# Four gathers open at a time in place of eighteen, in a deformable convolution at the end of a sequence of layers

## The chip, the cores and the metric

One Trainium2 chip, all 8 cores. The time is the device time of the slowest core in microseconds, the median of 3 runs. Before: 1756.27 us (1751.56 to 1758.08).

## The reference, cut to what matters

Four layers follow each other on an image of 2 x 64 x 64 x 256 in float32: a triangle attention with a feed-forward part, two attentions over all pixels, and a deformable 3x3 convolution. Only the last is touched:

```python
off = _conv3x3_same(x, offset_w)
dy, dx, mask = off[..., :K], off[..., K:2 * K], sigmoid(off[..., 2 * K:])     # K = 9 taps
py, px = ii + ky + dy, jj + kx + dx
# four corners of every sampled point, each a row of 256 channels
val = gather(y0i, x0i) * (wy0 * wx0)[..., None] + gather(y0i, x1i) * (wy0 * wx1)[..., None] \
    + gather(y1i, x0i) * (wy1 * wx0)[..., None] + gather(y1i, x1i) * (wy1 * wx1)[..., None]
out = jnp.einsum('bhwkc,kcf->bhwf', val * mask[..., None], dcn_w.reshape(K, C, F))
out = relu((out - moving_mean) * (gamma * lax.rsqrt(moving_var + 0.001)) + beta)
```

## The kernel before

Each core makes 16 rows of one image (8 tiles of 128 pixels). Earlier stages store a table `corners` in DRAM, one row of 4 x 256 floats for each pixel: the four corners beside each other. In the last stage one gather per tile and tap, 72 in all, brings 128 rows of 4 KB (0.5 MB) into one of 18 slots of `pix` (2 tiles x 9 taps). ScalarE scales the first corner, VectorE adds the other three for three taps at a time, TensorE transposes the blend and multiplies it by the tap's weights. GpSimd issues gather n as soon as the blend of gather n - 18, which held the slot before, is done. Before the first tile and before the fifth it also waits for the plan of that half (`planned`). The stage is built a second time under the name `again`, for offsets that reach outside the core's window; the trace shows no instruction of it.

Of the kernel before, what the change touches and what calls it, by code (L numbers as in the profile page):

```python
# [57 lines left out]
def wait(eng, sem, count):  # L58

    if count > 0:  # L60
        eng.wait_ge(sem, count)
# [2030 lines left out]
TAPS = 9  # L2092
# [331 lines left out]
def deformable(nc, chip, ctx, name, corners, constants, place, weight, window_done, planned, out):  # L2424
# [10 lines left out]
    LAST = OWN_TILES - 1  # L2435
    ALL_TAPS = OWN_TILES * TAPS
    PS = 2
    FINISH_AT = 2
    def sb(tag, shape, dt=F32):
        return ctx.enter_context(nc.sbuf_tensor(f"{name}_{tag}", shape, dt))  # L2440

    w, shift = constants.w, constants.shift
    pix = sb("pix", [P, PS, TAPS, 4 * C])
    blend = sb("blend", [P, R, C])
    bT = sb("bT", [P, 2, KC, P])
    y = sb("y", [P, 2, C])

    gathered = [[chip.sem(f"gathered{u}_{t}") for t in range(TAPS)] for u in range(PS)]
    first_corner, blended, turned, bT_copied, multiplied, finished = chip.sems(
# [11 lines left out]
    def gpsimd(pool):  # L2461
        pool.wait_ge(*window_done)
        for s in range(OWN_TILES):
            if planned and s % PER_SPAN == 0:
                pool.wait_ge(planned, s // PER_SPAN + 1)
            for t in range(TAPS):
                wait(pool, blended, (s - PS) * TAPS + t + 1)
                nc.gpsimd.indirect_dma_start(pix[:, s % PS, t, :], None, table, bass.IndirectOffsetOnAxis(  # L2468
                    place[:, s, t:t + 1], 0)).then_inc(gathered[s % PS][t], 16)

    def vector(dve):
        for s in range(OWN_TILES):
            for t0 in range(0, TAPS, TOGETHER):
                taps = range(t0, t0 + TOGETHER)
                for t in taps:
                    dve.wait_ge(gathered[s % PS][t], 16 * (s // PS + 1))
                dve.wait_ge(first_corner, s * TAPS + t0 + TOGETHER)
# [11 lines left out]
    def scalar(act):  # L2489
        def first(n):  # L2490
            s, t = divmod(n, TAPS)
            act.wait_ge(gathered[s % PS][t], 16 * (s // PS + 1))
            wait(act, turned, n - R + 1)
            nc.scalar.activation(blend[:, n % R, :], pix[:, s % PS, t, 0:C], ACT.Copy,  # L2494
                                 scale=weight[:, s, t, 0:1]).then_inc(first_corner, 1)

        def finish(s):

            act.wait_ge(multiplied, TAPS * (s + 1))
            wait(act, stored[s % 2], 16 * (s // 2))  # L2500
            nc.scalar.activation(y[:, s % 2, :], psum[:, 4 + s % 2, 0:C], ACT.Relu).then_inc(finished, 1)
# [3 lines left out]
        for n in range(ALL_TAPS):  # L2505
# [5 lines left out]
            if n + R - 1 < ALL_TAPS:  # L2511
                first(n + R - 1)
            if t == FINISH_AT and s > 0:
                finish(s - 1)
        finish(LAST)

    def tensor(pe):
# [8 lines left out]
        for n in range(ALL_TAPS):  # L2526
# [11 lines left out]
            m.then_inc(multiplied, 1)  # L2538

    return Stage(sync, gpsimd, tensor, scalar, vector)  # L2540


def conv_sequence(nc, x, wq, wk, wv1, wv2, wo, w1, b1, w2, b2, g_agg, be_agg, g_out, be_out,
# [29 lines left out]
    with ExitStack() as ctx:  # L2573
# [20 lines left out]
        with nc.sbuf_tensor("x_pairs", [P, PREFETCH, 2, C], F32) as x_pairs:  # L2594
            with ExitStack() as kept:
                constants = WindowConstants(nc, kept, x2, x_pairs, dcn_constants, *projection)
                with nc.cleanup_on_exit():
                    fg_rows = fg.rearrange("d y x -> d (y x)")
                    attention(nc, chip, "attention1", range(NT), fg_rows[0:D], fg_rows[D:2 * D], pixels(h), pixels(x1), 1.0, gamma,
                              None, None, store_x2, clear_rest, constants, y=y, affine=(g_out, be_out), prefetch=constants.load_pairs)  # L2600
                with nc.cleanup_on_exit():
                    window_attention(nc, chip, constants, x2, y, store, offset_constants, dcn_constants, x3_early)
            window_done = corners_stored, 16 * store.corner_count(last)

            def finish_window(sp):
                store.corners(sp, last, y[:, last % 2], corners_stored)

            with nc.cleanup_on_exit(), ExitStack() as kept:
                sampling_stage, planned = sampling(nc, chip, kept, x3, offset_constants, place, weight, outside, finish_window, x_pairs)
                run(nc, sampling_stage, deformable(nc, chip, kept, "dcn", corners, dcn_constants, place, weight, window_done, planned, out))  # L2610

        with nc.If(nc.values_load(outside[0:1, 0:1], min_val=0, max_val=1)):
            with ExitStack() as rest:
                channel = ChannelAttention(nc, rest)
                with ExitStack() as kept:
                    projection_constants = ProjectionConstants(nc, kept, channel, *projection)
                    with nc.cleanup_on_exit():
                        project2(nc, chip, x2, projection_constants, channel, qkc, v)
                with nc.cleanup_on_exit():
                    attention(nc, chip, "rest", range(WINDOW // TILE_ROWS, NT), qkc[D:2 * D], qkc[0:D], v, x2, float(CR) ** -0.5,  # L2620
                              None, channel, qkc[2 * D:3 * D], corner_store(corners, None), y=y, y_free=window_done)
            with nc.cleanup_on_exit(), ExitStack() as kept:
                run(nc, deformable(nc, chip, kept, "again", corners, dcn_constants, place, weight, window_done, None, out))
# [46 lines left out]
```

## Time and profile before

| | before |
|---|---|
| time, median of 3 | 1756.27 us |
| profiled execution, time / span | 1755.58 / 1753.8 us (core 3, the slowest) |
| spans of cores 0 to 3 | 1750.7, 1749.3, 1744.8, 1753.8 us |
| spans of cores 4 to 7 | 1729.3, 1736.9, 1736.4, 1735.4 us |
| granted TensorE clock, median of each die | 0.950 and 0.958 |
| busy: PE / DVE / ACT / POOL | 91% / 69% / 52% / 41% of the span |
| gathers of the stage, software queue | 72 issued from 1598.0 to 1714.1 us |

PE is TensorE, DVE VectorE, ACT ScalarE, POOL GpSimd. The span runs from the first to the last instruction of a core. The shares are averages over many stages; the stage of the change fills the last 156 us of core 3.

### The profile page before, as it was taken

What the parts mean: (1) busy time and instruction counts of PE and PEld (TensorE: products, weight loads), DVE (VectorE), ACT (ScalarE), POOL (GpSimd) and SP (SyncE); (2) the same over time, 40 slices, a digit from 0 to 9 for tenths busy, and PEclk for the clock granted to TensorE, in tenths of its full rate; (3) what the DMA queues carried; (4) which work ended last, traced back from release to release, by engine and by line L of the source; (5) the groups of instructions that cost most, each with busy time, mean ns of one, the idle gap of its engine ahead of it and who ended that gap; (6) DMA issues with size and microseconds to landing.
All of it is one profiled execution on the core that took longest, in us unless ns stands there. A gap on an engine that the chain in (4) does not pass through costs nothing. (4 is left out here: it accounts for less than half of the span.)

```text
span 1753.8 us, 42590 instructions; the slowest of 8 cores (1729.3 to 1753.8 us)
## 1 busy us (share of the span) xinstructions
PE 1588.0 (91%) x17480; PEld 1396.6 (80%) x17480; DVE 1210.4 (69%) x1812; ACT 919.6 (52%) x2123; POOL 713.7 (41%) x315
## 2 busy tenths in 40 slices
PE   7996799999999999946999999999997999995677
PEld 6883588888888888834999999999996799882465
DVE  2337798888888888616876876786746776645575
ACT  4665245555555555544556556556566555552343
POOL 1002899888888898715121101101102311015550
PEclk9998799999999999986999999999999899996788
DMA  3336311111111111013910000001101303036992
GB/s 85 68 68 207 83 38 34 44 46 44 35 44 46 44 34 38 19 50 117 262 31 27 1 26 27 3 25 26 31 1 61 89 29 82 10 80 214 334 304 94
DMA packets 96706, 127.17 MB, mean 73 GB/s; under 512 B 19205, under 2 KB 78489, under 8 KB 96505
## 3 DMA queue, kind: packets, MB, share of 16 engines
q1 hardware_dynamic: 84617, 81.23, 16.9%
q0 software_dynamic: 11888, 43.13, 7.4%
q8 instruction: 142, 2.33, 0.5%
q14 instruction: 59, 0.48, 0.1%
HBM read 81.85 MB, written 42.47 MB: 71 GB/s over the span
## 5 line engine op out<-in xcount | busy, mean ns | idle before, releaser
L823 POOL TENSOR_TENSOR W_pool<-V,v 128x2048 f32<-128x2048 f32 x96 | 491.3, 5184 | 88.3 <-PE psum L556 58.9
L799 DVE TENSOR_TENSOR W<-V,psum 128x2048 f32<-128x2048 f32 x160 | 400.2, 2550 | 6.8 <-ACT v L679 6.5
L1081 PE MATMUL psum<-attention_V_hi,attention_e_hi 128*128 128x258 f32 x1024 | 293.8, 287 | 4.8 <-DVE layer_y L1218 4.0
L1085 PE MATMUL psum<-attention_V_hi,attention_e_lo 128*128 128x258 f32 x1024 | 290.0, 283 | 0.0
L1083 PE MATMUL psum<-attention_V_lo,attention_e_hi 128*128 128x256 f32 x1024 | 288.4, 282 | 0.0
L1261 DVE TENSOR_TENSOR attention_e_lo<-attention_e,attention_e_hi 128x512 fp32r<-128x512 f32 x256 | 186.0, 730 | 110.5 <-ACT attention_e_hi L1151 110.0
L1150 ACT ACTIVATE attention_e<-psum 128x512 f32<-128x512 f32 x256 | 153.0, 598 | 186.3 <-PE psum L1034 186.0
L1081 PEld LDWEIGHTS psum<-attention_V_hi,attention_e_hi 128*128 128x128 f32 x1024 | 194.5, 190 | 16.2 <-issue 6.0
L1083 PEld LDWEIGHTS psum<-attention_V_lo,attention_e_hi 128*128 128x128 f32 x1024 | 195.1, 191 | 9.8
L1085 PEld LDWEIGHTS psum<-attention_V_hi,attention_e_lo 128*128 128x128 f32 x1024 | 194.4, 190 | 0.0
L556 PE MATMUL psum<-W,att 128*32 128x256 f32 x2560 | 180.3, 402 | 5.0 <-DVE W L799 4.9
L1171 DVE TENSOR_REDUCE attention_tops<-psum 128x1 f32<-128x512 f32 x256 | 163.7, 685 | 26.6 <-PE psum L1016 26.2
L1307 POOL TENSOR_TENSOR attention_x_in<-attention_x_in,attention_gain_row 128x256 f32<-128x256 f32 x32 | 33.8, 1056 | 363.4 <-DVE attention_e_lo L1261 363.4
L1151 ACT ACTIVATE attention_e_hi<-psum 128x512 fp32r<-128x512 f32 x256 | 151.8, 593 | 0.0
L556 PEld LDWEIGHTS psum<-W,att 128*32 128x32 f32 x2560 | 129.1, 183 | 23.3 <-issue 14.1
L2481 DVE SCALAR_TENSOR_TENSOR dcn_blend<-dcn_pix,weight,dcn_blend 128x256 f32<-128x256 f32 x216 | 91.0, 480 | 44.6 <-ACT dcn_blend L2494 35.4
L744 ACT ACTIVATE o<-psum,inverse_sums 128x256 f32<-128x256 f32 x256 | 117.9, 536 | 6.8 <-PE psum L556 6.8
L2536 PE MATMUL psum<-dcn_w,dcn_bT 128*128 128x256 f32 x288 | 86.8, 430 | 34.2 <-issue 27.1
L665 ACT ACTIVATE OT<-psum 128x64 f32<-128x64 f32 x128 | 28.7, 224 | 162.0 <-PE psum L569 160.2
L556 PE MATMUL psum<-W_pool,att 128*32 128x256 f32 x1536 | 109.2, 390 | 4.7 <-POOL W_pool L823 4.7
L1034 PE MATMUL psum<-attention_Q,attention_K 98*128 98x512 f32 x256 | 102.6, 401 | 5.0 <-ACT attention_e_hi L1151 4.4
L1863 PE MATMUL psum<-window_V_hi,window_e_hi 128*128 128x258 f32 x352 | 102.3, 291 | 0.7 <-DVE window_e_lo L2050 0.3
(250 smaller groups left out, 3224.1 us busy)
## 6 DMA issues: line engine op xcount, KB each, us to landing
corners_dram<-attention_zeros SPq DMA_DIRECT2D x20, 512.0 KB, 17.4
e_dram<-S SPq DMA_DIRECT2D x16, 512.0 KB
att<-e_dram SPq DMA_DIRECT2D x64, 128.0 KB, 2.8
x_dram<-layer_y SPq DMA_DIRECT2D x10, 512.0 KB, 5.1
x_in<-in_x_dram SPq DMA_DIRECT2D x32, 128.0 KB, 2.0
x_in<-in_x_dram SPq DMA_DIRECT2D x64, 64.0 KB, 2.9
x_row<-in_x_dram SPq DMA_DIRECT2D x32, 128.0 KB, 2.1
x_dram<-xn SPq DMA_DIRECT2D x32, 128.0 KB, 2.0
```

Source lines behind the costliest of these rows:

```text
L556: m_ = nc.tensor.matmul(psum[32 * q:32 * q + QUAD * HEADS, SUMS[c % 2], g * C:(g + 1) * C], heads[:, :, c * LC + l], slot[:, l, :], start= ...
L744: m_ = nc.scalar.activation(o[:, n % 2, g * C:(g + 1) * C], psum[:, SUMS[n % 2], g * C:(g + 1) * C], ACT.Copy, scale=inverse[:, s, c, g:g ...
L799: nc.vector.tensor_tensor(W[:, w % WS], V2[:, c * LC:(c + 1) * LC, :], psum[:, V1[s % 2], None, a * C:(a + 1) * C].broadcast_to([P, LC, C] ...
L823: nc.gpsimd.tensor_tensor(W_pool[:, w % WP], V2[:, c * LC:(c + 1) * LC, :], v1[:, s % 2, a, None, :].broadcast_to([P, LC, C]), ALU.mult).t ...
L1034: nc.tensor.matmul(psum[:, 4 + k % 2, at], K[:, k * P:(k + 1) * P], Q[:, t % 2, at], start=True, stop=True).then_inc(scored, 1)
L1081: nc.tensor.matmul(psum[:, j, 0:C + 2], e_hi[:, k % RING, part], V_hi[:, k, :], start=first, stop=False)
L1083: nc.tensor.matmul(psum[:, j, 0:C], e_hi[:, k % RING, part], V_lo[:, k, :], start=False, stop=False)
L1085: m = nc.tensor.matmul(psum[:, j, 0:C + 2], e_lo[:, k % RING, part], V_hi[:, k, :], start=False, stop=final)
L1150: nc.scalar.activation(e[:, k % RING, at], psum[:, 4 + k % 2, at], ACT.Exp, scale=scale)
L1151: nc.scalar.activation(e_hi[:, k % RING, at], psum[:, 4 + k % 2, at], ACT.Exp, scale=scale).then_inc(raised, 1)
L1171: nc.vector.tensor_reduce(tops[:, j, c:c + 1], psum[:, bank, :], AX.X, ALU.max).then_inc(unit_free, 1)
L1261: nc.vector.tensor_tensor(e_lo[:, k % RING, at], e[:, k % RING, at], e_hi[:, k % RING, at].bitcast(F32), ALU.subtract).then_inc(split, 1)
```

## The change

GpSimd waits, before it issues gather n, until gather n - 4 has landed. The semaphore of each slot counts 16 for each landing, so the wait is for 16 times the number of tiles that have used it. The wait for the free slot stays. The slots, the gathers, their order and all work on the other engines stay as they are.

```diff
@@ deformable
     PS = 2
+    OPEN = 4
     FINISH_AT = 2
@@ gpsimd
             for t in range(TAPS):
                 wait(pool, blended, (s - PS) * TAPS + t + 1)
+                if s * TAPS + t >= OPEN:
+                    before, tap = divmod(s * TAPS + t - OPEN, TAPS)
+                    pool.wait_ge(gathered[before % PS][tap], 16 * (before // PS + 1))
                 nc.gpsimd.indirect_dma_start(pix[:, s % PS, t, :], None, table, bass.IndirectOffsetOnAxis(
                     place[:, s, t:t + 1], 0)).then_inc(gathered[s % PS][t], 16)
```

## Rows read from the trace of the kernel before

**Rows 1.** Busy time by stretch, core 3: us, busy by engine, clock, DMA share, GB/s.

```profile
core 3: us, PE busy (x) PEld busy (x) DVE busy (x) ACT busy (x) POOL busy (x), PEclk, DMA share, GB/s
...
1720.00:1722.00 2.00, 2.00 (x8) 1.60 (x7) 1.28 (x3) 0.71 (x3) 0.00 (x0) 0.60 0.08 33
...
1600.00:1720.00 120.00, 75.24 (x320) 59.05 (x321) 75.81 (x194) 44.82 (x116) 67.85 (x71) 0.76 0.95 320
```

**Rows 2.** Timeline of VectorE, core 3: start, us, then idle time before.

```profile
1636.01 3.97 DVE L2481 SCALAR_TENSOR_TENSOR dcn_blend<-dcn_pix,weight,dcn_blend 128x256 f32<-128x256 f32 x9 [13.12 <-ACT dcn_blend L2494]
1641.04 11.78 DVE L2481 SCALAR_TENSOR_TENSOR dcn_blend<-dcn_pix,weight,dcn_blend 128x256 f32<-128x256 f32 x27 [1.05 <-ACT dcn_blend L2494]
...
1724.92 15.64 DVE L2481 SCALAR_TENSOR_TENSOR dcn_blend<-dcn_pix,weight,dcn_blend 128x256 f32<-128x256 f32 x36 [0.25 <-ACT dcn_blend L2494]
```

**Rows 3.** Timelines of GpSimd and ScalarE, core 3, first and fourth gather.

```profile
1598.02 0.94 POOL L2468 DMA_INDIRECT dcn_pix<-corners_dram,place  x1 [11.69 <-DVEq L2418]
...
1601.64 0.96 POOL L2468 DMA_INDIRECT dcn_pix<-corners_dram,place  x1 [0.27 <-issue]
...
1602.81 0.51 ACT L2494 ACTIVATE dcn_blend<-dcn_pix,weight 128x256 f32<-128x256 f32 x1 [4.43 <-DMA dcn_pix<-corners_dram,place]
...
1609.56 0.51 ACT L2494 ACTIVATE dcn_blend<-dcn_pix,weight 128x256 f32<-128x256 f32 x1 [1.79 <-issue]
```

## The prediction

> In the deformable stage of core 3 the transfers set the pace. From 1600 to 1720 us the DMA is busy 0.95 of the time at 320 GB/s while TensorE works 75 of 120 us [rows 1]; the 72 gathers run from 1598 to 1720 us, about 1.65 us each (122 us over 72, less the first latency). After the last one TensorE still has some 25 us of queued taps [rows 1, 2], because landings come in bursts: VectorE starves for 13.1 us before 1636, then runs 27 operations in a row, and at the end 36 in a row from 1724.9 to 1740.6 [rows 2]. Core 4 gets the same gathers evenly.
>
> The change removes no work. It adds 68 waits on GpSimd, and keeps 4 of the 18 buffers in flight. Two effects lie on the path.
>
> Gain: if gathers land in order and evenly, the last triple alone remains after the last landing, not four. Three triples of 3.93 us (15.64 us over 36 operations, nine to a triple) are at most 12 us [rows 2].
>
> Loss: issue to landing sets the rate once four are open. The first gather took 4.8 us from its issue at 1598.02 to ScalarE's use at 1602.81, so four open could go at 1.2 us each; the fourth, issued at 1601.64 and used at 1609.56 with its neighbours under way, took 7.9 us, which is 2.0 us each [rows 3]. Between 1.65 and 2.0 I take a mean of 1.85: 68 times 0.2 us is 14 us lost. A lagging DMA engine is also less well hidden by four than by eighteen.
>
> The sum is 1756 - 12 + 14 = 1758 us. TensorE needs 1.08 us a tap at full clock, so it can follow either rate.
>
> The strongest way to the other side, faster: the bursts themselves come from eighteen open gathers contending, the rate stays 1.65 us, and the whole 12 us is kept, at 1744 us.
>
> Predicted 1758 us, range 1740 to 1785; faster by over 0.5% 0.33, within 0.5% 0.29, slower by over 0.5% 0.38.

## The result: 0.63% faster, and the four slower cores are the ones that gain

The changed kernel took 1745.63 us (median of 20 runs) against 1759.62 us for the kernel before, a ratio of 0.9937 (95% interval 0.9917 to 0.9957), so 11 us less by the ratio. The forecast was 1758 us, with no clear change either way. The medians are of all 20 executions; the ratios and intervals, here and below, leave out those in which one die ran at a clearly lower granted clock (5 of these 20).

The page of the changed kernel, slowest core (core 4), the span and the chain of work that ended last:

```profile
span 1743.1 us, 42643 instructions; the slowest of 8 cores (1735.1 to 1743.1 us)
PE 1599.2 (92%) x17480; PEld 1400.1 (80%) x17480; DVE 1214.7 (70%) x1812; ACT 920.1 (53%) x2123; POOL 716.5 (41%) x315
DMA 5%; PE 2%; issue 1%; DVE 1%; POOL 0%; DVEq 0%; ACT 0%; POOLq 0%; ACTq 0%
```

The end of the chain now runs through landings of gathers (DMA 5%), where it ran through TensorE (6%) before. Core 3, changed kernel: busy time by stretch, in the columns of [rows 1], and the last rows of VectorE's timeline, to set beside [rows 2].

```profile
core 3: us, PE busy (x) PEld busy (x) DVE busy (x) ACT busy (x) POOL busy (x), PEclk, DMA share, GB/s
1591.00:1718.00 127.00, 89.97 (x397) 66.43 (x398) 93.57 (x237) 55.02 (x142) 72.00 (x72) 0.91 0.92 304
1718.00:1720.00 2.00, 2.00 (x13) 1.77 (x12) 0.63 (x3) 1.11 (x4) 0.00 (x0) 1.00 0.01 4
...
1708.08 4.02 DVE L2485 SCALAR_TENSOR_TENSOR dcn_blend<-dcn_pix,weight,dcn_blend 128x256 f32<-128x256 f32 x9 [1.81 <-ACT dcn_blend L2498]
1714.04 3.98 DVE L2485 SCALAR_TENSOR_TENSOR dcn_blend<-dcn_pix,weight,dcn_blend 128x256 f32<-128x256 f32 x9 [1.94 <-ACT dcn_blend L2498]
1719.39 3.98 DVE L2485 SCALAR_TENSOR_TENSOR dcn_blend<-dcn_pix,weight,dcn_blend 128x256 f32<-128x256 f32 x9 [1.37 <-ACT dcn_blend L2498]
```

The transfers are a little slower than before (304 GB/s in this stretch, 320 in that of [rows 1]), but the last triple starts 1.4 us after the one ahead is done and VectorE ends at 1723.4 us. Before, it had 36 operations in a row left at 1724.9. From the first gather's issue to the end of the core, the stage took 156.1, 157.8, 148.5 and 155.8 us on cores 0 to 3 before (mean 154.6) and 145.4, 146.9, 147.0 and 145.8 us after (146.3). On cores 4 to 7 the mean went the other way, 142.9 to 146.2 us. In each of the 20 executions of the kernel before that count below, the slowest core is one of the first four.

The trace also holds each packet of the gathers, so the stage can be cut in two. On cores 0 to 3 the time from the first issue to the last packet grew from a mean of 122.9 to 127.2 us, and the time from the last packet to the end fell from 31.6 to 19.2 us. On cores 4 to 7 these are 123.7 and 126.7, and 19.3 and 19.5 us. So the gain is a backlog of 12.4 us that is gone after the last packet, on one die alone, less 4.3 us of slower transfers. TensorE's clock has no part in it: from VectorE's last blend to the end core 3 took 13 us in both kernels.

What ScalarE waited for in this stage, core 3, kernel before and then after (waiter, what it waited for: us in total, times, longest):

```profile
ACT dcn_bT L2509 <- DMA corners_dram<-attention_zeros: 32.4, 7, 13.3
ACT dcn_bT L2509 <- PE psum L2522: 29.8, 43, 3.6
ACT dcn_blend L2494 <- DMA dcn_pix<-corners_dram,place: 9.4, 5, 4.4
```

```profile
ACT dcn_blend L2498 <- DMA dcn_pix<-corners_dram,place: 70.5, 70, 4.0
ACT dcn_bT L2513 <- PE psum L2526: 4.3, 7, 0.7
```

This is the reading that the forecast missed. Before, on this core, ScalarE waited for landings for only 9.4 us. It lost its time ahead of bT, the copy of a transposed blend, which waits for two things only: TensorE's transpose of that tap and TensorE's product of two taps earlier. The row names as releaser a store of zeros that had ended long before; the profile found no better one. After the change nearly all of the waiting is for landings, as it already was on cores 4 to 7 before.

### The profile page after: what moved, and what is told of

Read it like the earlier page. It is cut to its first block and busy times, and to the rows that moved or that the text cites. A ratio compares the mean times of both kernels' runs of the same rounds, so it can differ in the third digit from the quotient of the medians.

```text
span 1743.1 us, 42643 instructions; the slowest of 8 cores (1735.1 to 1743.1 us)
## 1 busy us (share of the span) xinstructions
PE 1599.2 (92%) x17480; PEld 1400.1 (80%) x17480; DVE 1214.7 (70%) x1812; ACT 920.1 (53%) x2123; POOL 716.5 (41%) x315
## 5 line engine op out<-in xcount | busy, mean ns | idle before, releaser
L2540 PE MATMUL psum<-dcn_w,dcn_bT 128*128 128x256 f32 x288 | 93.9, 458 | 16.9 <-ACT dcn_bT L2513 16.8
```

Of the source, the lines that this page charges most:

```text
L2540: m = nc.tensor.matmul(psum[:, 4 + s % 2, 0:C], bT[:, n % 2, k, :], w[:, t, k, :], start=False, stop=(t == TAPS - 1 and k == KC - 1))
```

## The experiments

Two theories. Theory 1, the forecast's own: with eighteen open, gathers land late and in bursts, and the backlog is paid at the end. Theory 2, formed after the first four runs below: the gathers do land in time, but on cores 0 to 3 one engine's completion reaches the next engine many us late while many gathers are open.

### Sixteen open (open16)

```diff
-    OPEN = 4
+    OPEN = 16
```

> The same waits as in the changed kernel, but sixteen gathers may be open, so that they hardly ever hold. Theory 1 (many open gathers land in bursts on some cores, and the backlog that VectorE and TensorE have after the last landing is what the limit of four removes): as the kernel before, 1752 to 1760 us, ratio 0.997 to 1.003, with one die's stage some 10 us longer than the other's and VectorE idle for over 8 us in front of a burst. Rival (the gain comes from the waits themselves, another pace of GpSimd or of its descriptors, and not from how many are open): about 1745 us, ratio near 0.994.

Measured: two executions count, at 1759.5 and 1765.0 us, against a median of 1758.2 us for 20 of the kernel before beside it (1752.97 to 1778.56); they are too few for an interval. Core 3 has the old waits and core 4 the even ones:

```profile
core 3 of [0, 1, 2, 3, 4, 5, 6, 7], span 1757.7 us
ACT dcn_bT L2513 <- DMA corners_dram<-attention_zeros: 44.0, 6, 14.4
...
core 4 of [0, 1, 2, 3, 4, 5, 6, 7], span 1744.1 us
ACT dcn_blend L2498 <- DMA dcn_pix<-corners_dram,place: 69.8, 70, 4.2
```

So, as far as two executions show, the added waits by themselves give nothing; the number open does.

### Eight open (open8)

```diff
-    OPEN = 4
+    OPEN = 8
```

> Eight open in place of four. Theory 1: bursts can be at most eight gathers deep, so 2 to 3 triples of blend may be queued at the end: 1744 to 1750 us, ratio 0.993 to 0.997. Rival (it needs the very low number because fewer open requests make the transfers of all cores cheaper): between the two, about 1752 us, and a last landing that is earlier in the kernel with four than in this one.

Measured: ratio 1.0001 (0.9967 to 1.0035). Both expectations were wrong: eight is no half-way value, it gains nothing. In its profile, of an execution of 1774.5 us, the ScalarE gaps of over 2 us ahead of bT add up to 47.8, 59.6, 6.9 and 41.1 us on cores 0 to 3, and to 2.0 us at most on cores 4 to 7. Core 2, the one spared, ended at 1736.3 us, the other three of its die at 1752.6 to 1772.7.

### Four open for the last 27 gathers only (tail4)

```diff
-                if s * TAPS + t >= OPEN:
+                if s >= OWN_TILES - 3:
```

> The wait of the changed kernel for the last 27 of the 72 gathers only (tiles 5 to 7); the first 45 are issued as before. Theory 1: only the backlog after the last landing costs time, and a burst in the middle is made up for while the transfers go on, so nearly the whole gain stays: 1744 to 1749 us, ratio 0.993 to 0.996. Rival (bursts cost time wherever they fall, since GpSimd then issues late and the transfers pause, or a lag once begun goes on): half of the gain or less, 1751 to 1757 us.

Measured: ratio 0.9919 (0.9879 to 0.9960), 1747.73 us: the whole gain. VectorE, core 3:

```profile
1626.32 3.98 DVE L2485 SCALAR_TENSOR_TENSOR dcn_blend<-dcn_pix,weight,dcn_blend 128x256 f32<-128x256 f32 x9 [11.96 <-issue]
...
1652.87 50.73 DVE L2485 SCALAR_TENSOR_TENSOR dcn_blend<-dcn_pix,weight,dcn_blend 128x256 f32<-128x256 f32 x117 [1.09 <-ACT dcn_blend L2498]
1704.07 4.02 DVE L2485 SCALAR_TENSOR_TENSOR dcn_blend<-dcn_pix,weight,dcn_blend 128x256 f32<-128x256 f32 x9 [0.47 <-ACT dcn_blend L2498]
```

The gap of 12 us is there in the first half, and is then made up: 117 operations (39 taps) in 50.7 us, 1.30 us a tap, faster than the gathers come. A stall costs next to nothing if enough gathers follow it.

### Four open for the gathers ahead of those (head4)

```diff
-                if s * TAPS + t >= OPEN:
+                if OPEN <= s * TAPS + t < (OWN_TILES - 3) * TAPS:
```

> The other half: the wait for gathers 4 to 44 only, and the last 27 issued as before. Theory 1: eighteen are open again at the end, bursts come back on one die, and most of the gain is lost: 1751 to 1758 us. Rival (bursts start from the first eighteen gathers that are issued at one go, and a steady flow then keeps itself): the gain stays, about 1746 us.

Measured: ratio 1.0010 (0.9984 to 1.0037): no gain. VectorE, core 3:

```profile
1675.22 3.98 DVE L2485 SCALAR_TENSOR_TENSOR dcn_blend<-dcn_pix,weight,dcn_blend 128x256 f32<-128x256 f32 x9 [1.28 <-ACT dcn_blend L2498]
...
1696.12 3.98 DVE L2485 SCALAR_TENSOR_TENSOR dcn_blend<-dcn_pix,weight,dcn_blend 128x256 f32<-128x256 f32 x9 [11.82 <-issue]
1710.03 3.99 DVE L2485 SCALAR_TENSOR_TENSOR dcn_blend<-dcn_pix,weight,dcn_blend 128x256 f32<-128x256 f32 x9 [9.94 <-ACT dcn_blend L2498]
1714.90 27.30 DVE L2485 SCALAR_TENSOR_TENSOR dcn_blend<-dcn_pix,weight,dcn_blend 128x256 f32<-128x256 f32 x63 [0.89 <-ACT dcn_blend L2498]
```

Even until the limit is lifted, then gaps of 11.8 and 9.9 us and seven triples (63 operations) left at the end. These two runs show that stalls near the end are the ones that cost time, and that they come back once many gathers may be open again. Both theories allow that, so the last pair takes the landings away from the engines that compute.

### Engines that wait for no gather, eighteen and four open (apart18, apart4)

```diff
+    still = sb("still", [P, 4 * C])
@@ gpsimd; OPEN is 18 in the one kernel, 4 in the other
-                wait(pool, blended, (s - PS) * TAPS + t + 1)
                 if s * TAPS + t >= OPEN:
                     before, tap = divmod(s * TAPS + t - OPEN, TAPS)
                     pool.wait_ge(gathered[before % PS][tap], 16 * (before // PS + 1))
...
+        for s in range(OWN_TILES - PS, OWN_TILES):
+            for t in range(TAPS):
+                pool.wait_ge(gathered[s % PS][t], 16 * (s // PS + 1))
@@ vector
+        nc.vector.memset(still[:], 0.5).then_inc(set_still, 1)
...
-                for t in taps:
-                    dve.wait_ge(gathered[s % PS][t], 16 * (s // PS + 1))
...
-                            out=slot, in0=pix[:, s % PS, t, k * C:(k + 1) * C], scalar=weight[:, s, t, k:k + 1],
+                            out=slot, in0=still[:, k * C:(k + 1) * C], scalar=weight[:, s, t, k:k + 1],
@@ scalar
-            act.wait_ge(gathered[s % PS][t], 16 * (s // PS + 1))
+            if n == 0:
+                act.wait_ge(set_still, 1)
+            if planned and t == 0 and s % PER_SPAN == 0:
+                act.wait_ge(planned, s // PER_SPAN + 1)
...
-            nc.scalar.activation(blend[:, n % R, :], pix[:, s % PS, t, 0:C], ACT.Copy,
+            nc.scalar.activation(blend[:, n % R, :], still[:, 0:C], ACT.Copy,
```

> ScalarE and VectorE read one constant tile in place of the gathered pixels and wait for no gather; all 72 gathers are still made, eighteen open at a time, each waiting only for the landing of the one eighteen before. The blend leaves the gathered data out. Theory 2 (on one die the engines stand still with their inputs there: TensorE's signals to ScalarE come late while many gathers are open): the gaps of over 2 us ahead of the copies bT stay on the four cores of one die, 20 to 45 us in sum for a core, though nothing there waits for a landing, and the blends of these cores take over 115 us where the other die's take about 95. Theory 1 (the bursts are late landings): no such gap on any core, and the 72 blends go through in about 95 us on all eight (1.31 us for each on VectorE).

> The same with four gathers open at a time. Theory 2: with few open the signals come in time, so the gaps ahead of bT are gone or under 8 us in sum on every core, and the blends take about 95 us on all eight. Theory 1: as with eighteen, about 95 us and no gap. If the gaps stay here on one die, the number of open gathers is not what delays the signals, and both theories lack something.

Measured: eighteen open 1796.1 us (three executions, 1795.9 to 1797.0), four open 1737.5 us (one execution). Spans with eighteen open, then with four:

```profile
die 0 (median of its cores): 1791.2 us, clock 0.938
die 1 (median of its cores): 1732.3 us, clock 0.950
```

```profile
die 0 (median of its cores): 1730.7 us, clock 0.956
die 1 (median of its cores): 1734.5 us, clock 0.953
```

Core 3 with eighteen open, waits of ScalarE and a piece of the timeline around one gap:

```profile
ACT dcn_bT L2519 <- DMA corners_dram<-attention_zeros: 67.2, 4, 17.8
...
1615.04 0.38 ACT L2519 ACTIVATE dcn_bT<-psum 128x256 f32<-128x256 f32 x1 [6.09 <-issue]
...
1617.35 0.63 PE L2532 MATMUL psum<-ident,dcn_blend 128*128 128x128 f32 x2
...
1632.01 0.39 ACT L2519 ACTIVATE dcn_bT<-psum 128x256 f32<-128x256 f32 x1 [16.19 <-issue]
...
1632.45 2.07 PE L2546 MATMUL psum<-dcn_w,dcn_bT 128*128 128x256 f32 x4 [14.47 <-issue]
```

The difference arises in this stage alone: core 3 issued its first gather at 1594.0 us with eighteen open, against 1598.0 in the kernel before, and its mean granted clock over the first 1590 us was 0.97 in both. Nor were the transfers slower: from the first issue to the last packet they took 121.8 us in the mean of cores 0 to 3, and 123.7 us with four open.

TensorE's last transposes ahead of this copy began at 1617.35; ScalarE copied at 1632.01, TensorE multiplied at 1632.45, and nothing in between waited for a transfer.

Two rivals can be read off the same trace. Is it GpSimd's issuing that holds the others back? Its last issue on core 3 began at 1685.56 us, and ScalarE's next gap, of 15.84 us, came after it:

```profile
1685.56 0.93 POOL L2472 DMA_INDIRECT dcn_pix<-corners_dram,place  x1 [0.71 <-issue]
...
1702.37 0.38 ACT L2519 ACTIVATE dcn_bT<-psum 128x256 f32<-128x256 f32 x1 [15.84 <-DMA corners_dram<-attention_zeros]
```

Or do the engines wait for their own instructions, queued behind the gathers? The queues that bring instructions moved no packet on core 3 from 1613 to 1713 us, while gap after gap ended at 1632, 1650, 1667, 1686 and 1702 us. These are all the queues of that stretch:

```profile
q0 software_dynamic: 8907, 32.40, 96.5%
q1 hardware_dynamic: 123, 0.11, 0.3%
```

So what goes with the gaps is the gathers that are under way. With four open, the blends of core 3 pass in two unbroken rows:

```profile
1596.98 28.53 DVE L2488 SCALAR_TENSOR_TENSOR dcn_blend<-dcn_still,weight,dcn_blend 128x256 f32<-128x256 f32 x66 [1.46 <-ACT dcn_blend L2504]
1625.94 64.90 DVE L2488 SCALAR_TENSOR_TENSOR dcn_blend<-dcn_still,weight,dcn_blend 128x256 f32<-128x256 f32 x150 [0.43 <-issue]
```

The ScalarE gaps of over 2 us ahead of bT (the first copy of the stage left out) add up to 82 to 90 us on cores 0 to 3 with eighteen open (twice what was expected), and to none on cores 4 to 7, nor on any core with four open. Theory 1 falls: the engines stand still on one die with no landing to wait for. Of theory 2 only that much is shown. Whether the signal between two engines is late, or the end of the work before it, these runs do not tell apart.

## Why the prediction was wrong

The forecast was 1758 us, a gain of 12 set against a loss of 14. The kernel took 1745.6 us (0.9937 of the kernel before).

**Main cause of the gain.** On cores 0 to 3, and in the profiles of all these runs only there, the computing engines stand still for 2 to 18 us at a time where eight or more gathers may be open, and the trace names no work that they wait for. The last stalls leave a backlog of blends after the last landing, and those four cores set the time. With four open the stalls are gone, and the time from the last packet to the end of these cores fell from a mean of 31.6 to 19.2 us. The number that shows that late data is not the reason: with engines that read a constant tile and wait for no gather at all, the kernel with eighteen open gathers still took 1796.1 us, with 82 to 90 us of such gaps on each of the four cores; with four open it took 1737.5 us, with none.

**The bound of the stage: right, with one omission.** Transfers do set the pace while they last, at 304 to 320 GB/s on core 3 in both kernels. But the forecast took the stage for the same on all cores, with landings that only happened to be even on core 4. The two dies differed from the start: from the first gather to the end the deformable stage took a mean of 154.6 us on cores 0 to 3 and 142.9 us on cores 4 to 7.

**"Landings come in bursts": the step whose mechanism failed.** The forecast saw VectorE idle for 13.1 us and then run 27 operations in a row, and took this for late landings. The waits said otherwise: on core 3 ScalarE waited 9.4 us in all for gathers, and some 68 us ahead of its copies of the transposed blends out of PSUM, 32.4 of them put down to a transfer that had long ended. On core 4 it waited 62.7 us for gathers. A burst made by late data starts with a wait of the engine that reads the data; this one started with a wait for TensorE.

**The gain of 12 us: right in size, though not for the reason given.** The backlog after the last landing is what the limit removes, and the forecast had read its length off VectorE's row. On cores 0 to 3 the time after the last packet fell by 12.4 us in the mean. With the limit on the last 27 gathers alone the kernel kept the whole gain (0.9919 of the kernel before) while stalls of 12 us stayed in the first half; with the limit on the earlier ones alone it kept none (1.0010).

**The loss of 14 us: the term of the sum that failed.** From the first issue to the last packet the transfers took 4.3 us longer on cores 0 to 3 and 3.0 us longer on cores 4 to 7. The net is 8.2 us less of stage on cores 0 to 3; the kernel gained some 11 us, since its time is that of the slowest core, and the four stages, 148.5 to 157.8 us before, now lie within 145.4 to 147.0. The forecast had put four open gathers at 1.85 us each, half way to the 2.0 us read from the fourth gather, which had taken 7.9 us from issue to use. It measured 1.75 us each on core 4 (71 gathers from 1598.8 to 1722.9), against 1.67 before. The fourth gather was a poor witness: it ran on one of the stalling cores with others issued right behind it, its row puts ScalarE's idle time down to "issue" and not to a landing, and in the changed kernel the same gather of that core took 5.7 us from issue to use (1594.59 to 1600.27). The view of transfers shows a better figure. Core 4, issues of the gathers with their median from issue to landing, before and after:

```profile
dcn_pix<-corners_dram,place POOLq DMA_INDIRECT x72, 19.9
```

```profile
dcn_pix<-corners_dram,place POOLq DMA_INDIRECT x72, 6.3
```

6.3 us over four is 1.58 us, under the 1.67 us at which they came anyway, so most of the 19.9 us had been time behind other gathers. At 1.75 us each, four take 7.0 us: an estimate of 0.7 us lies between a landing and the issue that waited for it, which would account for the slower rate. The Trainium skill, "DMA: Bandwidth & Descriptors", section "Anatomy of one DMA — SWDGE (gpsimd) path", gives a fit for one transfer from GpSimd of 2.0 us plus the bytes over 436e3; for 0.5 MB that is an estimate of 3.2 us. Here the first gather was in use 4.8 us after its issue began, 0.94 us of it GpSimd's own, so the measured time is longer than that fit.

**The other way that the forecast named**, 1744 us with the transfers at their old rate and bursts made by eighteen gathers contending, came out at nearly the right number and had half the reason: many open gathers do the harm, but not by landing late, and the rate did fall. That the number fits is in part luck: it left out the 4.3 us of slower transfers.

**"Eighteen hide a lagging DMA engine better than four": not seen.** Cores 4 to 7, which have no stalls, lost 3.3 us of stage in the mean, 3.0 of them before the last packet, about what the slower rate gives. No run here takes a lagging DMA engine by itself.

## What to carry to other kernels

Before a gap is put down to late data, look at which engine's wait comes first and whether that wait is for the data. Compare a slow core with one of the other die in the same stage: the kind of wait, not only its length, tells late data from a stall of another kind. And if transfers bound a stage, keep open only as many as the rate needs. Here that was four of 0.5 MB, where issue to landing divided by the number open was just under the time of one transfer. Many more made the transfers 3 to 4 us faster over the stage and left a backlog of 12 us on half of the cores; eight were no better than eighteen. Other numbers were not tried.

## What the runs showed of the hardware that was not expected

- Open gathers stall computing engines that wait for none of them, on cores 0 to 3 alone: single gaps up to 17.8 us in the kernel that reads a constant tile. It is not graded: with up to eight open there were 41 to 60 us of gaps on three of four cores and 6.9 us on the fourth, with up to eighteen 36 to 41 us on each, with four none.
- It is not TensorE alone. In the kernel with the limit on the last 27 gathers, VectorE's three steps of one triple on core 3, between which it waits only for its own writes to be done (`drain`), started at 1605.44, 1608.71 and 1613.07 us, at 1.28 us of work each:

```profile
1605.44 1.28 DVE L2485 SCALAR_TENSOR_TENSOR dcn_blend<-dcn_pix,weight,dcn_blend 128x256 f32<-128x256 f32 x3 [0.25 <-issue]
1608.71 1.28 DVE L2485 SCALAR_TENSOR_TENSOR dcn_blend<-dcn_pix,weight,dcn_blend 128x256 f32<-128x256 f32 x3 [1.99 <-issue]
1613.07 1.28 DVE L2485 SCALAR_TENSOR_TENSOR dcn_blend<-dcn_pix,weight,dcn_blend 128x256 f32<-128x256 f32 x3 [3.09 <-issue]
```

- The same four cores also lack events in their traces. Of the stage's 1152 landing events (72 gathers, 16 each), cores 0 to 3 hold 490 to 507 before, 796 to 932 after, and 241 to 320 in the run with eighteen open and no gather waited for; cores 4 to 7 hold all of them. So events are missing with four open too, where nothing stalls. The gaps in the record are why the profile gives no time to landing there.
- What stays open: by what path open gathers hold back the engines, and why on one die. A matmul's end is modelled in the profile, so a late end and a late signal look alike. That the missing events and the stalls have one cause, such as a full path for records or signals, is a guess. The Trainium skill, "NOTIFIC — the notification-queue block", section 7.1 ("Overflow: three behaviours, one of which stalls the engine"), says that the block's internal pipeline holds its producers back rather than lose a record, and that a count of such stalls above zero would mean that it had throttled an engine. The trace has engines held back for up to 17.8 us, but here events are missing as well, and no run here shows whether the recording itself takes part.
